# Two of sixteen low-half subtractions per tile on GpSimd instead of VectorE, in a decoder layer kept in float32 precision

**Trace summary.** One profiled execution on the slowest core, in us unless ns is written; L12 is line 12 of the kernel. 1 busy time (PEld: TensorE's weight loads), 2 busy tenths in 40 slices (PEclk: granted clock), 3 DMA queues, 4 the chain that ended last, 5 costly groups with the idle time before them and its releaser, 6 DMA issues.

```text
span 2073.8 us, 25289 instructions
## 1 busy us (share of the span) xinstructions
PE 1963.3 (95%) x9072; PEld 1605.2 (77%) x9072; DVE 1504.1 (73%) x2323; ACT 1168.7 (56%) x2560; POOL 163.8 (8%) x91
## 2 busy tenths in 40 slices
PE   5999999999999996999999999999998899999988
PEld 4778787877877875788888888888777777887876
DVE  7889898989898985555455455554546777877787
ACT  7768776777778674422222232222246777767772
POOL 0000000000000000000101001010100311100131
PEclk9999999999999998999999999999999999999999
DMA  4143434342525355515142240513440111110121
GB/s 164 54 159 126 165 128 160 104 175 100 193 95 179 122 185 206 185 45 183 52 132 95 89 165 19 182 68 116 158 134 23 67 67 67 67 42 25 67 67 46
DMA packets 116098, 231.99 MB, mean 112 GB/s; under 512 B 12379, under 2 KB 13147, under 8 KB 112901
## 3 DMA queue, kind: packets, MB, share of 16 engines
q1 hardware_dynamic: 101365, 196.80, 27.9%
q10 hardware_dynamic: 14608, 33.58, 4.2%
HBM read 179.68 MB, written 50.66 MB: 111 GB/s over the span
## 4 chain that ended last, share of the span: by engine, by line
PE 50%; issue 5%; ACT 3%; DVE 2%; POOL 0%; DMA 0%; POOLq 0%; SPq 0%; DVEq 0%; ACTq 0%
PE b_wide L87 7%; PE b_wide L88 7%; PE b_wide L89 7%; PE b_pair L89 6%; PE b_pair L88 6%; PE b_pair L87 6%; ACT c_pr L1749 2%; PE b_spare L87 2%; PE b_spare L89 2%; PE b_spare L88 2%; PE b_bias_sum L88 1%; PE b_bias_sum L89 1%; PE b_bias_sum L87 1%; PE b_wide L1470 1%; ACT c_ot_hi L1775 0%
## 5 line engine op out<-in xcount | busy, mean ns | idle before, releaser
L1875 ACT ACTIVATE b_relu<-b_wide 128x512 f32<-128x512 f32 x128 | 76.6, 598 | 504.4 <-PE b_wide L89 504.4
L2299 DVE TENSOR_TENSOR b_sq<-b_relu 128x512 f32<-128x512 f32 x128 | 88.5, 691 | 238.1 <-ACT b_relu L1875 237.9
L87 PE MATMUL a_joint<-a_wt_hi 128*128 128x512 f32 x512 | 205.2, 401 | 21.0 <-DVE a_wt_lo L757 21.0
L87 PE MATMUL b_wide<-b_in_hi,w_hi 128*128 128x512 f32 x512 | 202.5, 395 | 17.0 <-POOL b_in_lo L2044 17.0
L88 PE MATMUL a_joint<-a_wt_lo,a_wt_hi 128*128 128x512 f32 x512 | 200.9, 392 | 0.0
L89 PE MATMUL a_joint<-a_wt_hi,a_wt_lo 128*128 128x512 f32 x512 | 200.6, 392 | 0.0
L88 PE MATMUL b_wide<-b_in_lo,w_hi 128*128 128x512 f32 x512 | 200.2, 391 | 0.0
L89 PE MATMUL b_wide<-b_in_hi,w_lo 128*128 128x512 f32 x512 | 200.2, 391 | 0.0
L87 PE MATMUL b_pair<-b_wv_hi,b_sq_hi 128*128 128x512 f32 x512 | 199.3, 389 | 0.0
L89 PE MATMUL b_pair<-b_wv_hi,b_sq_lo 128*128 128x512 f32 x512 | 199.2, 389 | 0.0
L88 PE MATMUL b_pair<-b_wv_lo,b_sq_hi 128*128 128x512 f32 x512 | 199.2, 389 | 0.0
(11 more groups left out here) (315 smaller groups left out, 4789.1 us busy)
## 6 DMA issues: line engine op xcount, KB each, us to landing
a_wt<-w_dram SPq DMA_DIRECT2D x128, 512.0 KB, 3.6
b_w<-w_dram SPq DMA_DIRECT2D x128, 256.0 KB, 2.9
a_x<-x_dram SPq DMA_DIRECT2D x8, 1024.0 KB, 5.6
h_scratch<-a_h ACTq DMA_DIRECT2D x8, 1024.0 KB, 4.5
x_scratch<-a_x ACTq DMA_DIRECT2D x8, 1024.0 KB, 6.4
wc_scratch<-a_k ACTq DMA_DIRECT2D x32, 256.0 KB, 2.0
rc_scratch<-a_going ACTq DMA_DIRECT2D x32, 256.0 KB, 2.0
b_h<-h_scratch SPq DMA_DIRECT2D x8, 1024.0 KB, 5.7
```

The costliest lines, as they stand in the source:

```text
L87: nc.tensor.matmul(out, s_hi, m_hi, start=start, stop=False)
L1875: nc.scalar.activation(relu[:, o % 2], wide[o % 2][:], ACT.Relu).then_inc(relu_done.sem, 1)
L2299: nc.vector.tensor_tensor(sq[:, o % 2], relu[:, o % 2], relu[:, o % 2], ALU.mult).then_inc(sq_done.sem, 1)
```

**Timings so far.**

- median of three runs: 2073.49 us
- profiled execution: 2075.59 us
- its span, first to last instruction: 2073.8 us
- TensorE busy: 1963.3 us, 95% of the span
- VectorE busy: 1504.1 us, 73%
- ScalarE busy: 1168.7 us, 56%
- GpSimd busy: 163.8 us, 8%
- low halves of weight blocks (L757): 128 instructions, 153.9 us

**Reference program.**

```python
h1 = jnp.einsum('gmh,goh->gmo', xg, W1) + b1[:, None, :]
h2 = jnp.einsum('gmo,gho->gmh', h1, W2) + b2[:, None, :]
```

**Patch.** Blocks 3 and 10 are left out of VectorE's list. GpSimd makes their low halves, between its two `root` steps, with the same operands and a semaphore of its own (`wt_lo_aside`). TensorE waits for that semaphore at blocks 3 and 10, and at the others for the count of VectorE's low halves up to there (`low_count`).

```diff
+WT_LOW_ASIDE = (3, 10)
+def low_count(o):
+    return sum(i not in WT_LOW_ASIDE for i in range(o + 1))
...
-        wt_lo_ready = sig("wt_lo_ready", O)
+        wt_lo_ready = sig("wt_lo_ready", O - len(WT_LOW_ASIDE))
+        wt_lo_aside = sig("wt_lo_aside", len(WT_LOW_ASIDE))
...
-                    wt_lo_ready.item(pe, q, b, o + 1)
+                    if o in WT_LOW_ASIDE:
+                        wt_lo_aside.item(pe, q, b, WT_LOW_ASIDE.index(o) + 1)
+                    else:
+                        wt_lo_ready.item(pe, q, b, low_count(o))
...
+            def wt_low(q, b, i):
+                o = WT_LOW_ASIDE[i]
+                wt_hi_ready.item(pool, q, b, o + 1)
+                nc.gpsimd.tensor_tensor(wt_lo[:, o % SLOTS], wt[:, o % SLOTS], wt_hi[:, o % SLOTS].bitcast(F32),
+                                        ALU.subtract).then_inc(wt_lo_aside.sem, 1)
             def period(q, b, nxt):
                 root(q, nxt, 0)
+                wt_low(q, b, 0)
+                wt_low(q, b, 1)
                 root(q, b, 1)
             def closing(q, b):
+                wt_low(q, b, 0)
+                wt_low(q, b, 1)
                 root(q, b, 1)
...
                 for o in range(first, first + count):
+                    if o in WT_LOW_ASIDE:
+                        continue
                     wt_hi_ready.item(dve, q, b, o + 1)
```

**After the run.** New time over old: 0.9979, so close to no change.

The changed kernel takes 2070.05 us (median of 12 runs) against 2074.32 us (median of 12 runs of the kernel before on the same chips): a ratio of 0.9979, with a 95% interval of 0.9970 to 0.9988. That is 4.3 us less (2.5 to 6.2), where 5.1 were predicted, and the time lies 1.7 us above the predicted 2068.4. Of these 1.7 us, 0.8 are no misjudgement of the change: the prediction started from the median of three runs, 2073.49, and the twelve give 2074.32. The interval leaves out 1, so the kernel did become faster; but the time misses the prediction's own bound for "faster", 2069.3, to which it gave 0.58, and lies in "same", to which it gave 0.34. The profiled span fell from 2073.8 to 2068.9 us.

The account below looks back on a forecast made before the run. TensorE was taken as the bound, with 3.3 us of waits a period to win. Terms -4.9 (six periods), -1.0 (first), +0.8 (closing) sum to -5.1 us: 2070.5 against the profiled execution, 2068.4 as median; range 2064.0 to 2072.0.

Parts of the forecast that it names:

- faster: Outcome class for the whole kernel: a time below 2069.3 us, chance 0.58.
- same: Outcome class for the whole kernel: a time from 2069.3 to 2077.6 us, chance 0.34.
- Which wait can pay: First phase: block 10's removal can shorten TensorE's 1.11 us wait for block 11; block 3's only lengthens VectorE's idle time.
- Block 10, 0.86 us a period: Middle periods: 1.13 us saved, low half of v held 0.27; VectorE reaches block 11 0.86 us earlier.
- Block 3, 0.04 us a period: Middle periods: `first_term` 2.18 us late, less 1.13 saved and 1.01 idle, leaves 0.04 us lost at `running_sum`.
- Six periods, 4.9 us: Six like periods of the first phase: gain of 6 x (0.86 - 0.04) = 4.9 us.
- slower: Rival, chance 0.08: GpSimd starts block 10 after 304.4, holds two-input work 2.18 us; 8.2 us lost, 2081.7 us.
- First period, 1.0 us: First period: 1.13 - 1.27 + 1.13 = 1.0 us gained at block 11, bounds 0 and 2.26.
- Closing, 0.8 us lost: Last tile: +0.3 us from block 3 before ScalarE's exponential, +0.5 from block 9 held 1.61 us; 0.8 lost.
- no holding up: Rival, chance 0.12: the VectorE and GpSimd streams pass each other freely; 9.5 us gained, 2064.0 us.
- held to the end: Rival, chance 0.20: VectorE goes on only at GpSimd's recorded end; 2.9 us gained, 2070.6 us.
- Next wait: Rival, chance 0.10: TensorE's waits for k and block 15 grow by block 11's gain; time stays at 2073.5 us.

Follow-up runs that it names:

- block 3 alone: Against the kernel before, only block 3's subtraction goes to GpSimd, block 10's stays on VectorE: 2075.21 us, ratio 1.0000.
- block 10 alone: Against the kernel before, only block 10's subtraction goes to GpSimd, block 3's stays on VectorE: 2068.48 us, ratio 0.9970.
- the kernel without a moved closing: The changed kernel, but in the last tile (closing) all sixteen low halves stay on VectorE: 2068.69 us, ratio 0.9966 to the kernel before.
- the late start: The changed kernel, but GpSimd begins block 10 only when block 11 is cast: 2087.18 us, ratio 1.0056 to the kernel before.

**Why the prediction came out as it did, step by step.**

*Which wait can pay.* Held. Block 3's removal reaches no wait (block 3 alone: 1.0000), block 10's reaches block 11's (block 10 alone: 95.91 us a period).

*Block 10, 0.86 us a period.* Held. The low half of v was held for 0.20 us (predicted 0.27), `gated` was not stretched, and the wait for block 11 fell to 0.18 (predicted 0.25).

*Block 3, 0.04 us a period.* The size held, the path to it did not. The prediction let GpSimd in at the end of the VectorE instruction that it met, with the first instruction of `first_term` lasting about 3.4 us. GpSimd let that one pass as well, waited 1.95 us instead of 0.8, and held the second instruction, for 3.30 - 1.23 = 2.07 us. By the prediction's own words a wait for more than one instruction would make it wrong. It made no difference to the sum, because everything between there and `running_sum` is one uninterrupted list, and 2.07 us is less than 1.13 + 1.01.

*Six periods, 4.9 us.* 5.07 in the trace. One of the six gained 0.5 instead of 0.9. In it GpSimd's block 10 began 0.5 us later within the tile than in its neighbour (587.48 - 538.04 = 49.44 against 491.19 - 442.27 = 48.92), the low half of v was held for 1.85 - 1.22 = 0.63 us, and TensorE's wait for block 11 was 0.66 us. Such a period turned up in the traces of block 10 alone (96.81 us, nothing gained) and of the kernel without a moved closing, too. It is the rival "slower" on a small scale, and by its condition: ScalarE's cast of block 10 waited 0.73 us for its weights, against 0.22 in the neighbour.

*First period, 1.0 us.* 1.46 in the trace, within its bounds. The low half of v was held for 2.23 - 1.22 = 1.01 us instead of 1.27. The wait of about 2 us that the period begins with was followed by slower matmuls both before and after, so the clock does not explain the difference; in three of the other traces it was not followed by them.

*Closing, 0.8 us lost.* This term was mis-sized: 1.96 in the trace. VectorE and ScalarE do as reckoned. The exponential of `under_max` starts 1.3 us later, block 4's subtraction 0.2 us later (predicted 0.3, against the start of the tile's last product), and block 9's lasts 3.04 us, a hold of 1.8 (predicted 1.61). But TensorE's wait for block 4 is now one of 4.27 us, in place of two of 0.78 (block 3) and 2.98, and the four blocks behind it take 13.8 us from their first matmul to their last, against 12.8 before. TensorE's rows at block 4 and VectorE's at block 9 in the changed kernel, then TensorE's at block 4 in the kernel before:

```profile
756.28 0.79 PE L87 MATMUL a_joint<-a_wt_hi 128*128 128x512 f32 x1 [4.27 <-DVE a_wt_lo L780]
...
772.98 3.04 DVE L780 TENSOR_TENSOR a_wt_lo<-a_wt,a_wt_hi 128x1024 fp32r<-128x1024 f32 x1
```

```profile
763.01 0.79 PE L87 MATMUL a_joint<-a_wt_hi 128*128 128x512 f32 x1 [2.98 <-DVE a_wt_lo L757]
```

The windows behind that wait, in the same order:

```profile
756.20:760.00 3.80, 3.72 (x9) 2.95 (x10) 3.77 (x5) 3.77 (x4) 0.00 (x0) 0.50 0.02 4
760.00:764.00 4.00, 4.00 (x15) 3.19 (x14) 3.96 (x5) 1.12 (x2) 0.00 (x0) 0.75 0.22 78
```

```profile
763.00:766.00 3.00, 2.99 (x7) 2.41 (x8) 3.00 (x3) 2.97 (x3) 0.00 (x0) 0.51 0.06 20
766.00:770.00 4.00, 4.00 (x18) 3.26 (x18) 3.93 (x5) 1.86 (x3) 0.00 (x0) 0.94 0.25 84
```

The granted clock stands at half, the lower of its two levels (1.2 of 2.4 GHz), for longer than before. The prediction counted the wait and not the clock behind it. How long the clock stays down is not a matter of the wait's length alone: with block 3 alone the wait is 4.33 us and the four blocks take 12.8. What else decides it is open. Without the 1.0 us in those four blocks, the closing would have cost about 0.9 (an estimate, 1.96 - 1.0), near the predicted 0.8. Block 3 alone lost 0.2 there, and block 10 alone 0.4.

That the trace's sum comes out at 5.0 us, next to the forecast's 5.1, is in part luck: the 1.2 us too much in the closing are made up by 0.5 in the first period, 0.2 in the six and the 0.4 that lie ahead of the change.

*Holding or not, and how long.* The rival "no holding up" (2064.0) is refuted by the late start. The rival "held to the end" (2070.6) lies closer to the median than the forecast does, by 0.6 against 1.7 us, but not for its reason: the holds were 0.20 and 2.07 us, below the forecast's 0.27 and 2.18, not above. As a saving, the measured 4.3 us are nearer to the forecast's 5.1 than to this rival's 2.9; both predicted times start from the three-run median, which was 0.8 us too low. "Next wait" fell: the wait of 0.76 us at block 15 stayed as it was. The Trainium skill ("SBUF — State Buffer", "Who interferes with whom") has whichever of the two issues first keep the shared ports for the whole instruction, while the other blocks fully. The holds of 2.02 to 2.20 us, of instructions that met a GpSimd subtraction of 2.35 to 2.40 from its start, agree with the blocking, and are shorter than the recorded duration by 0.2 to 0.4.

**What to carry to other kernels.**

Work moved from VectorE to GpSimd is not by itself work taken off VectorE: read where the moved instruction will lie among VectorE's, add the time in which its neighbours stand still (here two-input instructions on SBUF and one copy), and look for a stretch that was not held up in the traces, as `gated`, which reads PSUM, was not. Here a stretch of 2.4 us carried exactly one subtraction, a second one lost nearly all that the first had won, and block 10 started 4.7 us later cost 16 us. A wait of TensorE of 2 us or more can cost more than its length: here most of them were followed by twelve matmuls that took 4.6 us instead of 3.0.

**What the runs showed of the hardware that was not expected.**

A copy of two elements per partition, with a single input, was held like a long instruction. In the closing it came behind GpSimd's block 3 and lasted 2.36 us, against 0.16 in the kernel before (745.04 in its timeline):

```profile
738.06 2.36 DVE L707 COPY a_mx<-a_m_last 128x2 f32<-128x2 f32 x1
...
737.13 3.25 POOL L630 TENSOR_TENSOR a_wt_lo<-a_wt,a_wt_hi 128x1024 fp32r<-128x1024 f32 x1 [33.90 <-ACT a_wt_hi L402]
```

GpSimd does not always get the next turn. In the closing (737.13) and with block 10 started later (307.26) its 3.25 us leave 0.90 for waiting, and it went ahead of the next VectorE instruction; with block 3 in the middle periods (257.46) its 4.30 us leave 1.95, and one more instruction passed it. What decides between the two was not tried.
